# Reordering the front of a fused adaLN, attention and FFN kernel: request order, store semaphores, gate products and fold banks

### What does this kernel compute?

```python
x = L0_attn_h                                        # (2, 1024, 512), f32
mod = (_silu(L0_c) @ L0_wmod).reshape(2, 6, 1, -1)   # six sections of 512 columns
sa, ca, ga, sb, cb, gb = (mod[:, i] for i in range(6))
ga = (2 * (ga >= 0) - 1) * jnp.maximum(jnp.abs(ga), 0.25)
gb = (2 * (gb >= 0) - 1) * jnp.maximum(jnp.abs(gb), 0.25)
h = _layernorm(x, axis=-1) * (1 + ca) + sa
# inside the attention, H=16 heads, D=128, blocks of M=16 tokens:
#   q = rmsnorm(rope(h @ Wq_c @ Wq_up)); k = rmsnorm(rope(h @ Wk)); v = h @ Wv
#   ck = rmsnorm(h.reshape(b, nb, M * HID) @ W_comp)     compressed keys
#   out = (attend(q, ck, ck) + windowed attend(q, k, v)) @ Wg (per group) @ Wo
x = x + ga * attention(h, ...)
h = _layernorm(x, axis=-1) * (1 + cb) + sb
x = x + gb * ffn(h, ...)                             # quantized gate, up, down
```

### Which lines change?

Only the front is changed; the attention and the FFN stay as they are.

- Requests: the first chunk of x goes ahead of the modulation sections 0 and 1. W_qkv moves from ScalarE's queue to SyncE's. The rope table, the constants and the zero stores are issued only after the first chunk's channels.
- Sections 3 and 4 are loaded after the second chunk of x, into space that the split compression weights use later, and their products run between the first chunk's operations.
- Query and value stores have a semaphore each, and the query store is issued ahead of the value's evictions.
- The gate rows of both batch elements come from one product: half of the 128 output rows belong to each. They run after compression products 3 and 11 into bank 4, and ScalarE copies them out.
- The last chunk's key transposes move from after product 3 to after product 4, and ScalarE splits weights 4 and 5 ahead of the last stores.
- Fold groups alternate between banks 4 to 7 and 0 to 3, and a group waits for the eviction of the group two before it. The loads of the fold weights start at the last key transposes, and no longer wait for the stores.

```diff
         for b in range(BATCH):
             sp.dma_start(ccol[:, :, b], cond[b].rearrange("(k p) -> p k", p=P), allow_slow_non_contiguous=True
                          ).then_inc(cond_in, 16)
+        load_x(0)
         sp.dma_start(first_two[:, 0], wmod[:, 0]).then_inc(shift_in, 16)
         sp.dma_start(first_two[:, 1], wmod[:, 1]).then_inc(scale_in, 16)
-        load_x(0)
+        sp.dma_start(raw_qkv[:], W_qkv).then_inc(w_in, 16)
         load_x(1)
+        for n in range(2):
+            sp.dma_start(mod_cols[:, n], wmod[:, 3 + n]).then_inc(cols_in[n], 16)
         load_x(2)
...
-        sp.wait_ge(zero_stored, 16 * BATCH)
-        sp.wait_ge(stored, STORES * CHUNKS)
-        sp.wait_ge(k_stored, 16 * CHUNKS)
+        for m in range(RING + EARLY_SPLITS - 1, M):
+            load_comp(m)
+        sp.wait_ge(kT_mm, CHUNKS)
         for n in range(4):
             load_go(n)
...
-        sp.wait_ge(comp_mm, M)
-        sp.dma_start(mod_more[:], wmod[:, 3:5]).then_inc(cols_in, 16)
-        for n in range(4, 8):
+        for n in range(4, 10):
             load_go(n)
...
             act.wait_ge(qc_mm, c + 1)
             if c:
-                act.wait_ge(stored, STORES * c)
+                act.wait_ge(q_stored, 16 * c)
             act.activation(q_out[:, :, 0], bank[4][:].rearrange("p (t n) -> p t n", t=CHUNK), ACT.Copy).then_inc(q_hi, 1)
...
+            store_query(c)
             act.wait_ge(v_copied, c + 1)
+            if c:
+                act.wait_ge(v_stored, 16 * c)
...
             if i >= 2:
                 key(i - 2)
+            if i == CHUNKS:
+                comp(EARLY_SPLITS)
+                comp(EARLY_SPLITS + 1)
             if i >= 1:
-                store_query_value(i - 1)
+                store_value(i - 1)
...
                 if i == 0 and g >= 2:
-                    pe.wait_ge(f_lo, HG * (g - 1) + f + 1)
+                    pe.wait_ge(f_lo, HG * (g - 2) + f + 1)
...
+        def gate_rows(n, arrived):
+            pe.wait_ge(arrived, 16)
+            for k in range(KC):
+                last = pe.matmul(bank[4][:], silu_rows[:, k], mod_two[:, n, k], start=(k == 0), stop=(k == KC - 1))
+            last.then_inc(gate_mm, 1)
+
+        pe.wait_ge(rows_done, 1)
         for m in range(M):
             comp(m)
-            if m == SPLITS - 1:
+            if m == EARLY_SPLITS - 1:
+                pe.wait_ge(q_lo, CHUNKS)
+                gate_rows(0, rows_in)
+            elif m == LAST_KEY:
                 key(CHUNKS - 1)
+            elif m == M - 5:
+                pe.wait_ge(gate_out, 1)
+                gate_rows(1, tail_in)
...
-        def gate_rows(n, arrived):
-            pe.wait_ge(arrived, 16)
-            for b in range(BATCH):
-                for k in range(KC):
-                    last = pe.matmul(bank[4 + b][:], silu_rows[:, b, k], later[n][:, k], start=(k == 0), stop=(k == KC - 1))
-            last.then_inc(gate_mm, 1)
...
 def fold_bank(g):
 
-    return 0 if g else 4
+    return 0 if g % 2 else 4
```

More of the change, by code:

```diff
@@ L164 @@
 EARLY_SPLITS = 4
+LAST_KEY = 4
+SHARE = P // BATCH
 STEPS = 16
@@ L183, in projection_buffers @@
         ckq=([P, BATCH, 2, NB], F32R))
-    return {name: sb(scope, name, shape, dt) for name, (shape, dt) in spec.items()}
+    made = {}
+    for name, (shape, dt) in spec.items():
+        if name == "comp_w":
+            with ExitStack() as early:
+                made["mod_cols"] = sb(early, "mod_cols", [P, 2, KC, C])
+        made[name] = sb(scope, name, shape, dt)
+    return made
 def front_block(nc, scope, sb, banks, bank, own, x_tok, W_qkv, W_comp, W_go, Wq_up, q_w, k_w, sink, cond, wmod,
                 s_down, table, kons, ident, csil, arena, q_parts, k_parts, v_parts, ck_parts, ckq_parts,
-                sinkb, sink_e, fold, ga, wup, modT2, row):
+                sinkb, sink_e, fold, ga, wup, modT2, row, rows4):
     sem = semaphores(nc, scope)
-    STORES = 2 * 16
     (hT, raw_qkv, wqc, wkv, hfull, ksq, kn, rope_all, ropa, ropb, q_out, k_out, v_out, v32, v_less, zeros, comp_raw,
@@ L206, in front_block @@
     raw_up = sb(scope, "raw_up", [P, H * D])
-    mod_more = sb(scope, "mod_more", [P, 2, KC, C])
-    later = [mod_two[:, 0], mod_two[:, 1], mod_more[:, 0], mod_more[:, 1]]
-    sign, mag, sdrow = (raw_up[:, n * C:(n + 1) * C] for n in range(3))
+    mod_cols = own["mod_cols"]
+    sdrow = raw_up[:, 0:C]
+    gates, sign, mag = rows4[:, 0:2], rows4[:, 2], rows4[:, 3]
     table_in, rope_in, cond_in, w_in, scale_in, small_in = map(sem, (
@@ L215, in front_block @@
     comp_in = [sem(f"comp_in{r}") for r in range(RING)]
+    cols_in = [sem(f"cols_in{n}") for n in range(2)]
     zeroed, w_split, csil_done, mod_mm, mod_done = map(sem, (
@@ L270, in _ @@
         load_x(3)
-        for m in range(RING // 2, RING + EARLY_SPLITS):
+        for m in range(RING // 2, RING):
             load_comp(m)
@@ L274, in _ @@
         sp.dma_start(mod_two[:, 0], wmod[:, 2]).then_inc(rows_in, 16)
-        for m in range(RING + EARLY_SPLITS, M):
+        for m in range(RING, RING + EARLY_SPLITS - 1):
             load_comp(m)
@@ L291, in _ @@
         sp.dma_start(sdrow, s_down.partition_broadcast(P)).then_inc(sd_in, 16)
-        for n in range(8, STEPS):
+        for n in range(10, STEPS):
             load_go(n)
         sp.wait_ge(zero_stored, 16 * (BATCH + 2))
+        sp.wait_ge(q_stored, 16 * CHUNKS)
+        sp.wait_ge(v_stored, 16 * CHUNKS)
+        sp.wait_ge(k_stored, 16 * CHUNKS)
     @block.scalar
@@ L403, in fold_high @@
                 act.activation(fold[:, g * HG + f, 0], bank[fold_bank(g) + f][:], ACT.Copy).then_inc(f_hi, 1)
-        for m in range(EARLY_SPLITS, M):
+        act.wait_ge(kqw_done, 1)
+        act.wait_ge(zeroed, 2)
+        for i in range(CHUNKS + 1):
+            if i < CHUNKS:
+                channels(i, i // (CHUNKS // BATCH))
+            if i == 0:
+                act.dma_start(rope_all[:], table[:, K_ROPE:K_ROPE + TPB * P]).then_inc(rope_in, 16)
+                act.dma_start(kons[:], table[:, 0:K_PERSIST]).then_inc(rope_in, 16)
+                for b in range(BATCH):
+                    act.dma_start(k_parts[b * (TPB + 1)], zeros[:].bitcast(F32)).then_inc(zero_stored, 16)
+                act.wait_ge(sink_steps, 1)
+                act.activation(sink_e[:], sink_e[:], ACT.Exp).then_inc(sink_steps, 1)
+            if i == 1:
+                act.wait_ge(cols_mm, 2)
+                act.activation(modT2[:, 0:KC], bank[7][:, 4 * KC:6 * KC].rearrange("p (k b) -> p k b", b=BATCH), ACT.Copy)
+                act.activation(modT2[:, KC:2 * KC], bank[7][:, 6 * KC:8 * KC].rearrange("p (k b) -> p k b", b=BATCH),
+                               ACT.Identity, bias=1.0).then_inc(cols_done, 1)
+            if i >= 1:
+                query_key_value(i - 1, (i - 1) // (CHUNKS // BATCH))
+            if i >= 2:
+                key(i - 2)
+            if i == CHUNKS:
+                comp(EARLY_SPLITS)
+                comp(EARLY_SPLITS + 1)
+            if i >= 1:
+                store_value(i - 1)
+            if i >= 2:
+                store_key(i - 2, (i - 2) // (CHUNKS // BATCH))
@@ L406, in _, with gate_row @@
+        def gate_row(n):
+            act.wait_ge(gate_mm, n + 1)
+            act.activation(gates[:, n], bank[4][:], ACT.Copy).then_inc(gate_out, 1)
+        for m in range(EARLY_SPLITS + 2, M):
             comp(m)
-            if m == EARLY_SPLITS:
+            if m == LAST_KEY + 3:
+                gate_row(0)
                 key(CHUNKS - 1)
-            elif m == EARLY_SPLITS + 1:
+            elif m == LAST_KEY + 4:
                 store_key(CHUNKS - 1, BATCH - 1)
+            elif m == M - 4:
+                act.wait_ge(zero_stored, 16 * BATCH)
+                act.wait_ge(q_stored, 16 * CHUNKS)
+                act.wait_ge(v_stored, 16 * CHUNKS)
+                act.wait_ge(k_stored, 16 * CHUNKS)
+            elif m == M - 1:
+                gate_row(1)
@@ L429, in _ @@
                        ).then_inc(ck_act, 1)
-        for n in range(4, STEPS):
+        for n in range(5, STEPS):
             go_high(n)
-            if n == 4:
+            if n == 5:
                 act.wait_ge(ck_dve, 3)
@@ L557, in _ @@
                           ck_pad[:, :, 0].bitcast(F32), ALU.subtract).then_inc(ck_dve, 1)
-        for n in range(4, STEPS):
+        for n in range(5, STEPS):
             go_low(n)
-            if n == 4:
+            if n == 5:
                 dve.wait_ge(up_hi, 1)
                 dve.tensor_tensor(wup[:, 1], raw_up[:], wup[:, 0].bitcast(F32), ALU.subtract).then_inc(up_lo, 1)
-            if n % 4 == 0:
-                fold_low(n // 4 - 1)
[L566 to L574, removed]
+            elif n == 6:
+                dve.wait_ge(gate_out, 1)
+                gate_steps(dve, gates[:, 0], sign, mag, ga, gate_step)
+            elif n == 10:
+                dve.wait_ge(gate_out, 2)
+                gate_steps(dve, gates[:, 1], sign, mag, row, row_step)
+            elif n == 14:
```

(101 more changed lines are left out.)

63 lines of the change are left out of this document (22 added, 41 removed).

### What did one profiled run look like?

How to read it: one execution, slowest core, us unless ns; L and a number is a source line. 1 busy time by engine, 2 the same in 40 slices (tenths; PEclk the granted TensorE clock), 3 DMA queues, 4 the chain that set the end, 5 groups by cost and what they waited for, 6 DMA issues and landing times. The chain is left out here.

```text
span 1051.5 us, 16048 instructions
## 1 busy us (share of the span) xinstructions
PE 944.2 (90%) x4782; PEld 786.5 (75%) x4782; DVE 677.7 (64%) x1260; ACT 563.4 (54%) x1554; POOL 558.3 (53%) x760
## 2 busy tenths in 40 slices
PE   5776889669999999999999999999848999999996
PEld 5676758457888888888778888888636777878784
DVE  1764355558888888888888888888748543242312
ACT  1563342147787777777777777777332322424221
POOL 0264000068888888888888888888303222221222
PEclk9898888869999999999999999999969999999999
DMA  7547741230312214122140231420081010020101
GB/s 242 171 161 255 286 174 61 80 98 29 126 36 97 78 43 135 30 91 90 41 138 26 62 121 41 138 66 11 11 319 61 1 44 37 1 80 1 41 0 42
DMA packets 52594, 93.66 MB, mean 89 GB/s; under 512 B 9904, under 2 KB 29360, under 8 KB 49712
## 3 DMA queue, kind: packets, MB, share of 16 engines
q1 hardware_dynamic: 41904, 64.52, 19.2%
q10 hardware_dynamic: 10624, 28.26, 7.6%
HBM read 75.33 MB, written 26.08 MB: 96 GB/s over the span
## 5 line engine op out<-in xcount | busy, mean ns | idle before, releaser
L926 PE MATMUL banks<-fold,aoT 128*128 128x512 f32 x768 | 194.1, 402 | 1.4 <-DVE aoT L1107 1.4
L1464 PE MATMUL banks<-hT,w_hi 128*128 128x512 f32 x704 | 172.8, 398 | 14.4 <-DVE w_hi L1513 12.6
L1464 PEld LDWEIGHTS banks<-hT,w_hi 128*128 128x128 f32 x704 | 133.1, 191 | 44.4 <-issue 12.6
L926 PEld LDWEIGHTS banks<-fold,aoT 128*128 128x128 f32 x768 | 140.7, 190 | 29.5 <-DVE aoT L1107 1.9
L1605 POOL TENSOR_TENSOR gus<-arena,gus 128x512 fp32r<-128x512 f32 x44 | 59.4, 1352 | 194.1 <-ACT gus L1507 194.1
L926 PE MATMUL banks<-k_st,qT 128*128 128x320 f32 (+6 forms) x768 | 123.5, 310 | 0.0
L1573 DVE SCALAR_TENSOR_TENSOR arena<-banks,sg,arena 128x512 f32<-128x512 f32 x44 | 33.0, 750 | 123.0 <-ACT arena L1502 123.0
L926 PEld LDWEIGHTS banks<-k_st,qT 128*128 128x128 f32 x768 | 109.8, 192 | 0.2
L1502 ACT ACTIVATE arena<-banks,sg 128x512 f32<-128x512 f32 x44 | 30.2, 687 | 137.1 <-PE banks L1464 137.1
L1431 PE MATMUL banks<-w_hi,gus 128*128 128x512 f32 x352 | 91.0, 399 | 10.8 <-POOL gus L1605 8.6
L926 PE MATMUL banks<-pp,v_st 128*128 128x512 f32 x360 | 99.5, 410 | 0.0
(11 more groups left out here) (184 smaller groups left out, 2012.4 us busy)
## 6 DMA issues: line engine op xcount, KB each, us to landing
arena<-in_wq_blocks ACTq DMA_DIRECT2D x8, 1056.0 KB, 4.9
wq_words<-in_wq_blocks ACTq DMA_DIRECT2D x8, 1056.0 KB, 7.0
w_lo<-wq_words SPq DMA_DIRECT2D x11, 768.0 KB, 13.8
go_raw<-in_w_go SPq DMA_DIRECT2D x16, 512.0 KB, 7.1
arena<-in_L_attn_h SPq DMA_DIRECT2D x16, 256.0 KB, 8.5
comp_raw<-in_w_comp SPq DMA_DIRECT2D x16, 256.0 KB, 5.2
v_parts<-v_out ACTq DMA_DIRECT2D x4, 1024.0 KB, 4.5
k_st<-k_parts SPq DMA_DIRECT2D x32, 128.0 KB, 2.6
```

The costliest lines, as they stand in the source:

```text
L926: last = pe.matmul(out, lhs[a], rhs[b], start=start and q == 0 and u == 0, stop=stop and q == n - 1 and u == 2)
L1464: last = pe.matmul(GU[2 * (n % 2) + w][:], parts[a][:, h, cols], hT[:, c % 2, x, k], start=(k == 0 and q == 0), stop=(k == KC - 1 and q == ...
```

### What were the times without the change?

| | before |
|---|---|
| time, median of 3 (lowest to highest) | 1054.21 us (1052.88 to 1054.54) |
| the profiled execution's own time | 1053.55 us |
| its span in the trace | 1051.5 us |
| PE matmul busy, whole span | 944.2 us (90%) |
| DVE, ACT, POOL busy, whole span | 677.7, 563.4, 558.3 us |
| DMA moved, whole span | 93.66 MB, 89 GB/s |

### Did it help?

New time over old: 0.9742, so faster.

The changed kernel took 1027.11 us, median of four executions (1023.58 to 1031.47), against 1054.38 us for the kernel before (1052.88 to 1056.42). The ratio is 0.9742 with a 95% interval of 0.9699 to 0.9785. The profiled execution took 1023.58 us, and its span is 1021.5 us. The changed kernel spreads over 8 us, more than the kernel before.

What follows compares the result with a forecast made beforehand. The prediction took the front to be bound by TensorE's work together with its waits for transfers and for the splitting and evicting engines. Its terms, 7 + 5 + 4 + 6 + 1 - 4 = 19 us, gave 1035 us, range 1026 to 1045.

Steps and rivals of the forecast that it cites:

- the columns: Fold phase: column products of sections 3 and 4, 9.0 us, move to around the first chunk; 5 us counted as hidden there.
- the semaphores: Query and value stores: separate semaphores attack ScalarE's 7.6 us wait before the query copy; 1 us more gained.
- the gate products: Fold phase: one gate product replaces two, removing half of 14.1 us busy time, 7 us.
- the waits of the compression phase: Compression phase: early splits and a gate product ahead of the last key transposes fill perhaps 6 of 12.9 us of waits.
- the loss of cover in the fold phase: Fold phase: nothing else to do while its weights are loaded, split and evicted; 4 us lost despite the second bank set.
- The start, 4 us: Start: first column products' 9.3 us transfer wait shrinks with tables requested later, normalization no longer follows modulation loads; 4 us net.
- The danger named: Chunk loop and fold: 2 MB of columns starve the loop, fold waits for weights, 1060 us; chance of slower 0.04.

Runs made afterwards that it cites:

- the repeated profile: The changed kernel run once more with no edit, as the yardstick: 1024.96 us, ratio 0.9716; its profiled execution took 1026.17 us.

### Why was the prediction right, and which of its steps were wrong?

The forecast was 1035 us with a range of 1026 to 1045, and faster; 1027.11 us was measured, at the lower edge. The direction and the place were right: all of the gain lies ahead of the attention block, whose first product moved from 205.26 to 174.66 us. The sum was 19 us and the measured gain 27 us, so the time fell inside the range by luck in part: terms that were too large (the columns, the semaphores) stood against terms that were too small (the gate products, the waits of the compression phase) or of the wrong sign (the loss of cover in the fold phase).

**The main cause** is that the gate products left the fold phase for waits of the compression phase. With the two halved products moved from there to behind the last compression product (the second into a bank of its own, ScalarE's copies of them moved along), the kernel took 1034.01 us in place of 1024.96, 9.1 us more, and TensorE's waits for compression weights rose from 2.6 to 8.7 us. No run put them back between the fold steps, where they stood before. Next comes the second set of PSUM banks: with one set, and the evictions in the order that it needs, the kernel took 1030.41 us, 5.5 us more, and the fold phase was 6.3 us longer. Moving the columns brought about 2 us, an estimate from two runs (below). Of the 29.3 us between 1054.23 and 1024.96 us in that comparison these make 16.6. The halved work, 14.1 - 7.3 = 6.8 us of TensorE's time where it stood before, would bring it to 23.4 us; that part is argued from the busy times, and the remaining 6 us weren't separated. Among them are the start order, the early splits and VectorE's cheaper gate steps (6.2 us for the first gate before, 4.7 us after).

Point by point:

- *One gate product in place of two, 7 us.* The work did shrink, from 14.1 to 7.3 us. But the term missed that the products need not be on the path at all. With each issued twice at its new place, the compression phase grew by only 1.0 us, from 29.3 to 30.3 us, for 7 us more work. The place made them free; the halving would have counted where they had stood.
- *The columns, 5 of 9 us.* Mis-sized, and by a wrong picture of both places. In the fold phase they cost 6.1 us and not 9 (the kernel before without them took 1048.12 us in place of 1054.23), because VectorE's 6.2 us of gate steps, which they had covered, came to light as a wait of 4.88 us. At the start they cost 4.0 us (1021.00 us without them, against 1024.96). One half of them took 6.99 us there and the other 3.63 us, as the first ran at a granted clock of about 0.5. They are not hidden in the idle time of the first chunk: without them the third key transposes started 9.2 us earlier (80.41 against 89.63 us), and 3.6 us of that were lost again by the start of the attention. The net was about 2 us, if both costs may be set against each other.
- *The start, 4 us, since the first column products waited for their transfer behind tables.* This reason failed. Their wait grew from 9.3 to 13.8 us with 1 MB of x now ahead of them (with the old start put back it was 9.4 us), while the transposes of the first chunk came 6.7 us earlier (20.65 against 27.38 us). With the columns, the chunk loop ended 2.7 us later than before. With the start put back alone the median was 1029.48 us, 4.5 us more, but on another chip, and the profiled execution, 1024.39 us, showed no such loss, so its worth stays open. Without the columns the changed chunk loop did end 6.6 us sooner than before (80.41 against 86.98 us), so the columns took back what the other changes up to there had won.
- *Waits of the compression phase, 6 of 12.9 us.* Right in kind, too small. Of the two waits, 8.6 us for split weights and 4.3 us for the rope, 3.1 us are left, and TensorE runs less of the phase at the lower clock. The phase is 5.4 us shorter with 7.3 us more in it, so 12.7 us of it were filled or regained.
- *Minus 4 us, as the fold phase loses the gate and column products that covered its loads, splits and evictions.* The wrong sign. Taking away 23.1 us of such products shortened the phase by 27.9 us. They had been cover for VectorE's work, as the kernel before without columns shows. But the second set of banks took away most of the need: with one set 61.6 us from the first fold step to the attention, with two 55.3, so with one set a loss like the predicted one, of 6.3 us, is there. What the term left out is the clock: the same 192 fold instructions were busy for 50.9 us before and 45.6 us after.
- *Separate store semaphores, 1 us.* ScalarE's 7.6 us of waiting for a value store are gone, and nothing is seen to move with them. From the fourth chunk's first transposes to the third key transposes it took 24.4 us before (62.57 to 86.98) and 24.5 us after (65.17 to 89.63), and the last key transposes started 8.7 us behind these both before (95.72) and after (98.36). No gain of this term shows, though no run separated it.

The danger named, that the 2 MB of columns starve the chunk loop and the fold waits for its weights, came true only in part: the columns held up the chunk loop by 9.2 us, so that it ended 2.7 us later than before, but the fold's waits for split weights were 3.2 us in place of 4.0. Whether the load or the products held it up is not separated.

The clock added to several terms. In the kernel before, the fold steps that followed the wait of 3.96 us and the column products began at a granted clock of 0.50 (1.2 GHz; 0.50 from 141.2 to 145 us and from 168 to 171 us) and were back at 1.00 (2.4 GHz) by 150 and 172 us; after the change the fold phase runs at 1.00 throughout in its profile. The Trainium skill, TensorE: Matmul & The Clock Gate, section "HAM oscillation — how this bites in real kernels", describes a kernel whose waits for data also let the clock fall, so that each burst after a wait starts slowly. This trace agrees: compression products after a wait took 0.52 us each in place of 0.35. The section's remark that more PSUM buffering gave its kernel no further gain does not carry over here, where the second set of banks was worth 5.5 us.

### What carries over to other kernels?

Work with few dependencies is worth most where TensorE waits anyway: two 3.6 us products placed among the compression products, where TensorE waited for keys and split weights, were free, and twice as much cost 1.0 us, while the same two behind the last compression product cost 9 us. Before counting a product's busy time as gain, look at what the other engines do under it, since taking it away may only uncover their work. Where two evicting engines also split the next weights, a second set of banks takes evictions out of TensorE's way. In the kernel before no wait of TensorE named the evictions, as other products stood in between; with these gone and one set of banks kept, 3.0 us of waits did.

### What did the runs show of the hardware that was not expected?

**A wait costs twice, and more work can cost almost nothing.** With each gate product issued once, and waits left, the stretch from 105 to 112 us had a clock of 0.64 and 4.98 us busy of 7. With each issued twice, and no wait left, the whole phase ran at 1.00, and 7 us of extra work lengthened it by 1.0 us.

**The clock fell during narrow products, with no idle time in the row.** The column products have two columns each. In the kernel before (stretches of TensorE's busy time and granted clock):

```profile
159.00:164.00 5.00, 5.00 (x45) 4.80 (x44) 4.39 (x8) 0.00 (x0) 0.00 (x0) 1.00 0.00 0
164.00:168.00 4.00, 4.00 (x22) 4.00 (x22) 2.84 (x4) 0.00 (x0) 0.00 (x0) 0.54 0.04 6
```

They began at the full clock, and after 5 us the clock was at 0.54, with no idle time between. In the changed kernel the clock was at 0.53 from 28 to 32 us, again in column products with almost no idle time. Not every such stretch did this: 32 of them from 41.33 us in the changed kernel were followed by 0.55 between 46 and 49 us, but the same 32 from 42.48 us, in the kernel with its gate products behind the compression, by 1.00.

**The clock row reads 1.00 in the start, and the durations say half speed.** TensorE's timeline of the changed kernel:

```profile
20.65 3.65 PE L682 MATMUL banks<-identity,arena 128*128 128x128 f32 x16
...
28.41 6.99 PE L725 MATMUL banks<-csil,mod_cols 128*128 128x2 f32 x32 [0.34 <-ACT modT L325]
...
39.59 1.91 PE L682 MATMUL banks<-identity,arena 128*128 128x128 f32 x16
41.33 3.63 PE L725 MATMUL banks<-csil,mod_cols 128*128 128x2 f32 x32
```

From 31 to 34 us the granted clock was 0.50 and from 40 to 43 us 1.00, which goes with 6.99 and 3.63 us for the same 32 products. But the first 32, from 13.83 us, took 6.96 us, and the 16 transposes from 20.65 us took 3.65 us and not 1.91, where the row reads 1.00. So the first products ran at the lower speed, whatever the row says.

**Part of the changed kernel's spread arises in its first 31 us.** The columns of section 1 took about 4.0 us in three profiles of the changed start and 6.8 us in two (those with one set of banks and with the gate products issued twice), while the row read 0.90 to 1.00 from 24 to 28 us in the first three and 1.00 in the other two. By the durations TensorE reached full speed in that stretch in the first three and only later in the other two; why is open. It put the columns of section 3 2.1 to 2.6 us later. A second part comes later: in the repeated profile, as in three others, a key store's issue took 1.9 to 2.3 us on ScalarE's queue in place of 0.38, and the last query product then waited 3.5 to 3.9 us in place of 2.05.
